# One stage for the norm and attention's projection, and six of sixteen drive products of the scan on GpSimd

## The diff under test

In the scan, six instead of five of the sixteen drive products are GpSimd's. The norm and the projection become one stage: it works on two images at once (one on partitions 0 to 63, the other on 64 to 127), keeps the normalized tokens on the chip for the projection, and still writes them to DRAM for the addition after attention. ScalarE takes over the bias, the scale and the casts of the split; the parts lie in a ring of four buffers; q is stored from the SyncE queue and k from the GpSimd queue, with one transfer for the three parts. Values are stored 9 wide, so that attention's weights of 32 columns for a tile run into the values of the tiles behind it; only nine of the output rows are stored. The bias of the values is added after attention.

```diff
-POOL_PAIRS = (1, 4, 7, 10, 13)
+POOL_PAIRS = (1, 4, 6, 9, 12, 14)
...
-def qkv(nc, sems, A):
...
+def norm_qkv(nc, sems, A):
+    N = 2 * NJ
+    done_by = [min((CH * (j + 1)) // KT, NKT) for j in range(NJ - 1)] + [NKT]
+    tiles_of = [range(a, b) for a, b in zip([0] + done_by, done_by)]
     last_rows = L - (NKT - 1) * KT
+    pieces = [(4, 0, done_by[4]), (6, done_by[4], NKT)]
     with ExitStack() as ctx:
         m = Place(nc, "qk", ctx, sems)
+        center, mean, eps = m.sb("center", [128, 128]), m.sb("mean", [128, 128]), m.sb("eps", [128, 1])
+        w, b, sc = m.sb("w", [128, 2 * C]), m.sb("b", [2 * C, 1]), m.sb("sc", [2 * C, 1])
+        wv, ident_f = m.sb("wv", [128, C]), m.sb("ident", [128, 128])
+        RX, RW, RP = 4, 3, 4
+        x, a2 = m.sb("x", [128, RX, CH]), m.sb("a2", [128, 2, LP])
+        sq, ln, rstd = (m.sb(n, [128, RW, CH]) for n in ("sq", "ln", "rstd"))
+        qk, rest = m.sb("qk", [2 * C, 2, 2, CH]), m.sb("rest", [2 * C, 2, 2, CH])
+        parts = m.sb("parts", [2 * C, RP, 2, 3, CH], BF16)
+        v = m.sb("v", [128, 2, 2, HEADS, NKT, HD + 1])
+        now, peak = m.sb("now", [128, N]), m.sb("peak", [128, 1])
         both, flag = m.sb("both", [1, 2]), m.sb("flag", [1, 1], I32)
+        ps_cen = [m.bank(f"ps_cen{i}") for i in range(2)]
+        ps_var = m.bank("ps_var")
+        ps_qk = ctx.enter_context(nc.psum_tensor("qk_ps_qk", [128, 2, 512], F32))
+        ps_v = ctx.enter_context(nc.psum_tensor("qk_ps_v", [128, 2, 512], F32))
         ps_peak = m.bank("ps_peak")
+        w_in, scaled, filled, v_filled = m.sem("w_in"), m.sem("scaled"), m.sem("filled"), m.sem("v_filled")
+        x_in = [m.sem(f"x_in{i}") for i in range(RX)]
+        q_out, k_out = [m.sem(f"q_out{i}") for i in range(RP)], [m.sem(f"k_out{i}") for i in range(RP)]
+        a2_out, v_out = m.sem("a2_out"), m.sem("v_out")
+        names = ("cen_mm", "squares", "var_mm", "lns", "rstds", "a2_done", "qk_mm", "qks", "firsts", "rests",
+                 "seconds", "thirds", "v_mm", "v_done")
+        (cen_mm, squares, var_mm, lns, rstds, a2_done, qk_mm, qks, firsts, rests, seconds, thirds, v_mm,
+         v_done) = (m.done(n, 4) for n in names)
         peaks, turned, flagged, stored = m.sem("peaks"), m.sem("turned"), m.sem("flagged"), m.sem("stored")
         block = ctx.enter_context(nc.Block())
+        NW = 16 * 10
+        def columns(n, s):
+            i, j = divmod(n, NJ)
+            b = i + 2 * s
+            return slice(b * L + j * CH, b * L + j * CH + CH)
+        def store(eng, n, t, sem):
+            thirds.wait(eng, n)
+            i, j = divmod(n, NJ)
+            for s in range(2):
+                first = (i + 2 * s) * HEADS
+                rows = A["qk_rows"][t][:, first:first + HEADS].rearrange("a h d t -> (h d) a t")
+                eng.dma_start(rows[:, :, j * CH:j * CH + CH], parts[C * t:C * t + C, n % RP, s, :, :]).then_inc(sem[n % RP], 16)
         @block.sync
         def _(sp):
+            for t, a in ((center, "c_center"), (mean, "c_mean"), (eps, "c_eps"), (b, "b_qk"), (sc, "c_qscale"),
+                         (ident_f, "c_ident")):
                 sp.dma_start(t[:], A[a]).then_inc(w_in, 16)
+            for s in range(2):
+                sp.dma_start(w[C * s:C * s + C, :], A["W_qk"]).then_inc(w_in, 16)
+                sp.dma_start(wv[C * s:C * s + C, :], A["W_v"]).then_inc(w_in, 16)
+            for n in range(N + 6):
+                if n < N:
+                    cen_mm.wait_free(sp, n, RX)
+                    for s in range(2):
+                        sp.dma_start(x[C * s:C * s + C, n % RX, :], A["t2"][:, columns(n, s)]).then_inc(x_in[n % RX], 16)
+                if n >= 6:
+                    i, j = divmod(n - 6, NJ)
+                    store(sp, n - 6, 0, q_out)
+                    for at, lo, hi in pieces:
+                        if at == j:
+                            v_done.wait(sp, n - 6)
+                            for s in range(2):
+                                sp.dma_start(A["vals"][(i + 2 * s) * HEADS:(i + 2 * s) * HEADS + HEADS, :, (HD + 1) * lo:(HD + 1) * hi].rearrange("h p n -> p h n"),
+                                             v[:, i, s, :, lo:hi, :].rearrange("p h t d -> p h (t d)")).then_inc(v_out, 16)
             sp.wait_ge(flagged, 4)
             sp.dma_start(A["masks_vanish"], flag[:]).then_inc(stored, 16)
             sp.wait_ge(stored, 16)
+            sp.wait_ge(v_out, 16 * 2 * 2 * len(pieces))
+            for i in range(RP):
+                sp.wait_ge(q_out[i], 32 * len(range(i, N, RP)))
         @block.tensor
         def _(pe):
+            for d in (cen_mm, var_mm, qk_mm, v_mm):
+                d.start(pe)
+            pe.wait_ge(w_in, NW)
+            pe.wait_ge(filled, 1)
+            for n in range(N + 3):
+                if n < N:
+                    pe.wait_ge(x_in[n % RX], 32 * (n // RX + 1))
+                    a2_done.wait_free(pe, n, 2)
+                    pe.matmul(ps_cen[n % 2][:, 0:CH], center[:], x[:, n % RX, :], start=True, stop=True).then_inc(cen_mm.sem, 1)
+                if 1 <= n <= N:
+                    u = n - 1
+                    squares.wait(pe, u)
+                    lns.wait_free(pe, u, 1)
+                    pe.matmul(ps_var[:, 0:CH], mean[:], sq[:, u % RW, :], start=True, stop=True).then_inc(var_mm.sem, 1)
+                if n >= 3:
+                    u = n - 3
+                    i, j = divmod(u, NJ)
+                    a2_done.wait(pe, u)
+                    qks.wait_free(pe, u, 1)
+                    for s in range(2):
+                        half = slice(C * s, C * s + C)
+                        mm = pe.matmul(ps_qk[:, s, 0:CH], w[half, :], a2[half, i, j * CH:j * CH + CH],
+                                       start=True, stop=True)
+                    mm.then_inc(qk_mm.sem, 1)
+                    v_done.wait_free(pe, u, 1)
+                    for g, t in enumerate(tiles_of[j]):
+                        for s in range(2):
+                            half = slice(C * s, C * s + C)
+                            mm = pe.matmul(ps_v[:, s, C * g:C * g + C], a2[half, i, KT * t:KT * t + KT], wv[half, :],
+                                           start=True, stop=True)
+                    mm.then_inc(v_mm.sem, 1)
+            pe.wait_ge(peaks, N + 1)
             pe.matmul(ps_peak[0:1, 0:2 * C], peak[:], ident_f[:], start=True, stop=True).then_inc(turned, 1)
+        @block.scalar
+        def _(act):
+            for d in (squares, lns, rstds, qks, firsts, seconds):
+                d.start(act)
+            act.preload_act_table_set("natural_log_exp_and_others")
+            act.wait_ge(w_in, NW)
+            act.wait_ge(scaled, 1)
+            for n in range(N + 5):
+                if n < N:
+                    cen_mm.wait(act, n)
+                    var_mm.wait_free(act, n, RW)
+                    act.activation(sq[:, n % RW, :], ps_cen[n % 2][:, 0:CH], ACT.Square).then_inc(squares.sem, 1)
+                if 1 <= n <= N:
+                    u = n - 1
+                    var_mm.wait(act, u)
+                    rstds.wait_free(act, u, RW)
+                    act.activation(ln[:, u % RW, :], ps_var[:, 0:CH], ACT.Ln, bias=eps[:]).then_inc(lns.sem, 1)
+                    lns.wait(act, u)
+                    a2_done.wait_free(act, u, RW)
+                    act.activation(rstd[:, u % RW, :], ln[:, u % RW, :], ACT.Exp, scale=-0.5).then_inc(rstds.sem, 1)
+                if 3 <= n < N + 3:
+                    u = n - 3
+                    qk_mm.wait(act, u)
+                    rests.wait_free(act, u, 2)
+                    act.wait_ge(peaks, max(u - 1, 0))
+                    act.activation(qk[:, u % 2, :, :], ps_qk[:, :, 0:CH], ACT.Identity, bias=b[:],
+                                   scale=sc[:]).then_inc(qks.sem, 1)
+                    qks.wait(act, u)
+                    for o in (q_out, k_out):
+                        act.wait_ge(o[u % RP], 32 * (u // RP))
+                    act.activation(parts[:, u % RP, :, 0, :], qk[:, u % 2, :, :], ACT.Copy).then_inc(firsts.sem, 1)
+                if 4 <= n < N + 4:
+                    u = n - 4
+                    rests.wait(act, u)
+                    act.activation(parts[:, u % RP, :, 1, :], rest[:, u % 2, :, :], ACT.Copy).then_inc(seconds.sem, 1)
         @block.vector
         def _(dve):
+            for d in (a2_done, rests, thirds, v_done):
                 d.start(dve)
+            dve.memset(a2[:, :, L:LP], 0.0).then_inc(filled, 1)
+            dve.wait_ge(w_in, NW)
+            dve.tensor_tensor(b[:], b[:], sc[:], ALU.mult).then_inc(scaled, 1)
+            for n in range(2, N + 6):
+                if n < N + 2:
+                    u = n - 2
+                    i, j = divmod(u, NJ)
+                    rstds.wait(dve, u)
+                    squares.wait(dve, u)
+                    dve.tensor_tensor(a2[:, i, j * CH:j * CH + CH], ps_cen[u % 2][:, 0:CH], rstd[:, u % RW, :],
```

(132 more changed lines are left out.)

## The computation

```python
h = tok(x)
h = _layernorm(h + mamba_block(h))
h = _layernorm(h + experts(h))          # the stage before the change
h = _layernorm(h + attention(h))        # its norm of the input and its projection are changed
h = _layernorm(h + top_half_ffn(h))

def attention(x):                        # 8 heads of 8 channels
    qkv = x @ W_qkv + b_qkv              # q, k, v
    attn = softmax(q * SCALE @ k.T + block_mask)   # the mask is 0 or -1000
    return attn @ v

def selective_scan(u, dt, A, Bm, Cm, D): # 128 channels x 32 states
    h = exp(dt * A) * h + dt * Bm * u    # step by step over the tokens
    y = (h * Cm).sum(states) + u * D
```

## The kernel as it stood

| what | before |
| --- | --- |
| median of 3 runs | 5376.9 us (5375.57 to 5382.34) |
| the profiled execution's own time | 5373.53 us |
| span of its profile | 5371.9 us, mean granted TensorE clock 0.835 |
| busy share of the span | TensorE 79%, VectorE 74%, ScalarE 57%, GpSimd 35% |
| GpSimd's products with C in the scan, from 700 to 1700 us | 339 (sixteen in a part) |
| last VectorE operation of the experts | starts at 2379.33 us, 0.56 us long |
| first and last VectorE operation of the norm | start at 2398.80 and 2421.67 us |
| first projection result on VectorE | at 2443.11 us; the next ones 6.4 us apart as a rule |

### Profiler output for the unedited kernel

One profiled execution on the slowest core, in us unless ns is written; L12 is line 12 of the kernel. 1 busy time (PEld: TensorE's weight loads), 2 busy tenths in 40 slices (PEclk: granted clock), 3 DMA queues, 4 the chain that ended last, 5 costly groups with the idle time before them and its releaser, 6 DMA issues. The chain is left out here.

```text
span 5371.9 us, 88804 instructions
## 1 busy us (share of the span) xinstructions
PE 4266.8 (79%) x24208; PEld 1340.5 (25%) x24208; DVE 3966.8 (74%) x4656; ACT 3048.6 (57%) x6198; POOL 1879.9 (35%) x1858
## 2 busy tenths in 40 slices
PE   5856677777777775986579999999999999999657
PEld 1223111111111122434422222222222222222222
DVE  2458799999999932654498888888888888887124
ACT  2457455555555545120048777777777777787434
POOL 0022799999999921011002121111121121121131
PEclk9988566666666687995579999999999999999888
DMA  5356211111111021024412222222222222221342
GB/s 113 86 156 236 61 42 42 41 32 37 41 42 41 29 77 44 21 57 121 137 33 51 50 50 50 50 44 43 43 50 50 50 50 49 45 48 29 91 119 54
DMA packets 209174, 336.83 MB, mean 63 GB/s; under 512 B 77010, under 2 KB 164988, under 8 KB 207996
## 3 DMA queue, kind: packets, MB, share of 16 engines
q1 hardware_dynamic: 148664, 237.91, 18.4%
q0 software_dynamic: 51680, 88.47, 6.1%
q10 hardware_dynamic: 8420, 5.42, 0.4%
HBM read 212.96 MB, written 117.76 MB: 62 GB/s over the span
## 5 line engine op out<-in xcount | busy, mean ns | idle before, releaser
L1832 DVE TENSOR_REDUCE sb_att_pm<-att_ps_m 128x2 f32<-128x784 f32 (+10 forms) x1920 | 1873.3, 1026 | 384.5 <-PE att_ps_m L1791 327.4
L1814 ACT ACTIVATE sb_att_prob<-att_ps_s 128x448 f32<-128x448 f32 (+5 forms) x3744 | 1701.1, 535 | 593.3 <-PE att_ps_s L1762 512.0
L1857 POOL DMA_DIRECT2D mid_att<-sb_att_o x896 | 448.1, 501 | 2141.4 <-ACT sb_att_o L1821 2013.5
L1762 PE MATMUL att_ps_s<-sb_att_qb,sb_att_kb 64*128 64x448 bf16 (+5 forms) x3744 | 926.2, 355 | 135.8 <-issue 56.7
L1777 PE MATMUL att_ps_o<-sb_att_prob,sb_att_vh 128*32 128x448 f32 (+5 forms) x7488 | 1003.4, 542 | 0.0
L914 DVE TENSOR_TENSOR_SCAN sb_scan_h<-scan_ps_dt,sb_scan_last,sb_scan_drive 128x448 f32<-128x448 f32 x896 | 963.7, 1131 | 0.0
L946 POOL TENSOR_TENSOR sb_scan_ch<-sb_scan_h,sb_scan_mid 128x896 f32<-128x896 f32 x448 | 921.1, 2078 | 8.3 <-DVE sb_scan_h L914 7.7
L878 ACT ACTIVATE scan_ps_dt<-scan_ps_dt,sb_scan_a_neg 128x448 f32<-128x448 f32 x896 | 506.6, 604 | 587.6 <-PE scan_ps_dt L852 587.6
L1791 PE MATMUL att_ps_m<-sb_att_kb,sb_att_qb 64*128 64x392 bf16 (+10 forms) x3840 | 621.6, 353 | 145.0 <-DVE sb_att_pm L1832 83.6
L1762 PEld LDWEIGHTS att_ps_s<-sb_att_qb,sb_att_kb 64*128 64x128 bf16 x3744 | 275.9, 93 | 982.4 <-ACT sb_att_prob L1814 870.8
L852 PE MATMUL scan_ps_dt<-sb_scan_dtq,sb_scan_sel 96*128 96x448 bf16 x896 | 364.0, 503 | 193.6 <-DVE sb_scan_h L914 193.6
(11 more groups left out here) (260 smaller groups left out, 3847.6 us busy)
## 6 DMA issues: line engine op xcount, KB each, us to landing
sb_att_qb<-mid_q_rows SPq DMA_DIRECT2D x768, 49.0 KB
sb_scan_mid<-mid_mamba SPq DMA_DIRECT2D x28, 896.0 KB
mid_mamba<-sb_inp_res POOLq DMA_DIRECT2D x28, 672.0 KB, 6.2
mid_dt_parts<-sb_inp_parts POOLq DMA_DIRECT2D x28, 672.0 KB, 6.4
sb_att_kb<-mid_k_rows SPq DMA_DIRECT2D x128, 147.0 KB
mid_att<-sb_att_o POOLq DMA_DIRECT2D x896, 15.8 KB
sb_norm_o<-mid_att SPq DMA_DIRECT2D x84, 168.0 KB
mid_vals<-sb_qk_v SPq DMA_DIRECT2D x4, 3200.0 KB
```

The lines of the kernel that those rows point to most:

```text
L1762: mult = pe.matmul(ps_s[s][:, live:CH], kb2[rows, p, k0:k0 + KT], qb2[rows, p, q0 + live:q0 + CH], start=True, stop=lo >= hi)
L1814: act.activation(prob[:, s, kt % 4, live:CH], ps_s[slot(p, tile, NT, NS)[0]][:, live:CH], ACT.Exp).then_inc(exps.sem, 1)
L1832: dve.tensor_reduce(pm[:, h, t, 2 * k:2 * k + 2], ps_m[s][:, :, 0:w], AX_X, ALU.max).then_inc(max_read.sem, 1)
L1857: pool.dma_start(A["att"][bass.ds(n * 4 + k, 1), :, c * CH:c * CH + CH].rearrange("g r t -> (g r) t"), o4[32 * k:32 * k + HD + 1, bank, :] ...
```

## Expected

VectorE was taken to bound the scan and TensorE at its lower clock the projection. Savings of 20 (scan), 109 (norm and projection) and 5 us (attention) from 5377 gave 5243 us, range 5195 to 5290.

## On the chip

Change in run time: -2.3%.

The changed kernel takes 5255.17 us (median of 4 runs, 5248.83 to 5258.15) against 5377.95 us before (median of 4): ratio 0.977, 95% interval 0.9756 to 0.9783, about 123 us less.

What follows compares the result with a forecast made beforehand.

Steps and rivals of the forecast that it cites:

- The scan: Scan, bound by VectorE: moving one drive product to GpSimd levels both at 45.3 us, gaining about 20 of 30 us.
- The discount: Scan: only about 20 of 30 us expected, since two level engines cannot hide each other's jitter.
- The rival for the scan: Scan: GpSimd keeps waiting 0.72 us per product, costing 118 us; with a 12 us stage step, 5417 us; slower 0.03.
- the step that failed: Merged norm and projection: TensorE 9.5 to 12 us at low clock, ScalarE and VectorE 6 at higher; 8 on average.
- perhaps 9.5: Merged stage: us per step at the low clock if the two images' 64-row matmuls overlap, against about 12 otherwise.
- The sum of the stage: Experts' end to attention's start: 112 us of steps plus 40 for loads, filling and draining, 152 from 261; gain about 109.
- Attention: Attention's inner loop: shorter loads of values, not waited for before, counted as a gain of 5 us.

## Looking back

### Why the prediction was right in total and wrong about the step

**The main cause.** The kernel is 123 us faster because three things left the path, and two stages became one. One drive product of sixteen moved from VectorE, which was full (busy 295 of 300 us), to GpSimd, which had room (275 of 300): alone that gave 31.8 us (5348.7 against 5380.5; the scan in the trace shrank by 28). The bias of the values left the projection, where it was a matmul of one row and 37% of TensorE's time per step: alone 45 us (5335.3). Values 9 instead of 32 wide gave 20 us more (5315.7 with both). Norm and projection as one stage on two images, with the other division of work and the buffers that came with it, gave the remaining 26 to 29 us. So of the 91 us between the experts and attention about 40 belong to the bias, 25 to the width of the values and 26 to the merging, by the traces of these kernels (304.4, 264.8, 239.4 and 213.3 us).

**The scan: mechanism right, term too small.** I read 46.4 us of VectorE's work and 43.2 of GpSimd's in the 47.2 us that one image's part of a chunk takes, saw that moving one product makes the two level, and took 20 of 30 us because neither could hide the other's jitter any more. The scan shrank by 28.8 us in the trace, nearly all of 28 x 1.09 = 30.5. The discount was not needed: VectorE stood idle 0.6 us in all before its 896 scans after the change, and GpSimd's own idle time fell instead. The products are made three pairs ahead of the scans that use them; that this distance is what held the jitter is my reading, and no run varies it.

**The rival for the scan.** It said that GpSimd would keep waiting 0.72 us at each product, 118 us on 168 of them (0.72 x 168 is in fact 121). That wait was slack: GpSimd came early and waited for VectorE's scan to free a slot. After the change its idle time before a product was 51.7/168 = 0.31 us. Here an engine's wait for the engine that sets the pace shrank when it was given more to do; it was not a price of each operation.

**The merged stage: the step that failed.** The prediction said the step would be TensorE's, 9.5 to 12 us at its lower clock, or ScalarE's and VectorE's 5 to 6 us at the higher, and took 8 on average. In the middle of the stage it is about 9.7 us, and neither of the two sets it. TensorE's work in a step is 6.6 us, not 9.5 to 12, in a stretch with a granted clock of 0.65. The values cost 1.65 us a step (23.1/14) instead of the 4.6 that I carried over, and the queries and keys 1.57 instead of 3.7, mainly because the two images' 64-row matmuls run side by side: at a granted clock of 0.50 four records for both images take 1.87 us, as two records for one image did before (1.86). The Trainium skill, in "TensorE: Matmul & The Clock Gate" (Part 3: Packing small matmuls), says that small matmuls on distinct row groups run at the same time; this trace agrees, with those 1.87 us. The prediction had this only as "perhaps 9.5", and there too high: its own terms with both halved give 3.7/2 + 4.6/2 + 3.8 = 8.0. Two smaller shares go on top: part of the stage ran at the higher clock, and without the bias matmuls between them the values' matmuls cost one image less as well (48.3 us for all of them against 64.0, when the bias was taken out alone).

What sets the step is an order across the engines. VectorE copies a step's values behind the normalization of a later chunk, a difference and a maximum; the normalization needs ScalarE's logarithm and exponential, which need the variance and centering matmuls, which TensorE does after the values' matmuls, which wait for the copy. The ring is 9.3 us in the timeline of a step, of which TensorE's matmuls at the lower clock are 4.9. With the copies moved ahead of the normalization and nothing else, the waits for them fell from 36 to 6 us and the kernel to 5235.5 us, 20 us lower. TensorE then waits for its tokens instead, 32 us in all, which SyncE loads only behind the stores of older chunks. I had added up the work of each engine and did not follow the one buffer of the values round the engines; busy shares (57, 41 and 41 of 90 us) show only that some such ring is there, the timeline shows which.

**The sum of the stage.** From the experts to attention's first operation on ScalarE I expected 152 us; it is 167.5, from 2354.9 us, when the last operation of the experts ends, to 2522.4 us. So 94 instead of 109 us came of it. From the first values' matmuls of the stage to the last (2386.5 to 2499.5 us) the thirteen steps take 113 us. Eleven of them take 7.3 to 11.6 us each, in the ring or with a wait for tokens on top; the last two, when no new tokens come in, take about 4. That is 8.7 us on average where I had taken 8: 9 us of the miss, and the other 6 or 7 lie in filling and draining. The two misses of the step had opposite signs, a TensorE cost that was too high and a ring that was not seen. That an average of 8 us came so near is luck.

**Attention: term not there.** I counted 5 us for shorter loads of values. From its first matmul to its last output attention takes 2345.0 instead of 2346.2 us: its loop did not wait for those loads, as the prediction itself had noted. And 2.8 us were lost before its first matmul; SyncE takes 2.4 us longer to issue the first loads, those of k above all (below).

The total of 5243 us was 12 us low: 9 us too little for the scan, 15 too much for the stage, 4 too much for attention's loop and 3 for its first loads make 13, and the rest is the spread of a few us between executions. So it is near partly because a term that was too small stood against terms that were too large.

### What to carry to other kernels

Where two engines share a kind of work and one is full, moving one unit gave nearly its whole duration (28.8 of 30.5 us), though it left both busy 98% of their time; that work was made three steps ahead of its use, which may be why. In a new pipeline over in-order engines, add up the work of each engine, and then follow each single buffer from its writer to its reader and back through everything that stands before them in their engines' order: here that ring was 9.3 us where the busiest engine had 6.6. Do the same for a queue that issues loads behind stores: once the ring was shortened, the wait for tokens loaded behind stores was the next. When a merge of stages brings other edits with it, put those into the old stages first: here they were 65 of the 91 us, and the merging, with the rest of the edits, 26.

### What the runs showed of the hardware

Behind a wait the work itself can be slower. In the kernel with the copies of the values moved ahead, a centering matmul of 128 x 448 took 0.99 us at 2392.16 us, and 1.86 us directly behind a wait of 4.92 us for its tokens; the granted clock was 1.00 and 0.50 of full speed there, the two levels of TensorE's clock (2.4 and 1.2 GHz). Behind the three later waits for tokens (4.57, 11.57 and 10.92 us) it took 1.86 us again. A wait is not the only way there: the projection before the change had 0.50 from 2443 to 2527 us while TensorE was busy 80.5 of 84 us. TensorE's timeline in the kernel with the copies moved ahead:

```profile
2392.16 0.99 PE L1514 MATMUL qk_ps_cen<-sb_qk_x,sb_qk_center 128*128 128x448 f32 x2 [0.92 <-DVE sb_qk_a L1604]
...
2401.62 1.86 PE L1514 MATMUL qk_ps_cen<-sb_qk_x,sb_qk_center 128*128 128x448 f32 x2 [4.92 <-DMA sb_qk_x<-mid_t]
```

The parts of k lie outermost in DRAM after the change, and attention's first load of three parts takes SyncE 0.87 us to issue where it took 0.30; a load of one part takes 0.33, about as before (0.30). Its queue after the change, and then before, three parts and one part:

```profile
2542.46 0.87 SPq L1784 DMA_DIRECT2D sb_att_kb<-mid_k_rows  x1
...
2545.44 0.33 SPq L1784 DMA_DIRECT2D sb_att_kb<-mid_k_rows  x1
```

```profile
2661.60 0.30 SPq L1704 DMA_DIRECT2D sb_att_kb<-mid_k_rows  x1
...
2663.33 0.30 SPq L1704 DMA_DIRECT2D sb_att_kb<-mid_k_rows  x1
```

The next load of three parts took 0.74 us, so the price is not a fixed one. At attention's start, where the loads are waited for, SyncE's first twelve row loads and six k loads go out in 8.5 instead of 6.1 us.

And half the bytes did not land in half the time. The stores of the values in two pieces, in runs of 612 and of 288 bytes, by the transfers of the changed kernel from 2400 to 2525 us (KB each, us from issue to landing):

```profile
mid_vals<-sb_qk_v SPq DMA_DIRECT2D x4, 612.0 KB, 8.4
...
mid_vals<-sb_qk_v SPq DMA_DIRECT2D x4, 288.0 KB, 7.3
```

The Trainium skill, in "DMA: Bandwidth & Descriptors" (Specifications), asks for 512 bytes or more in a run for the full rate. The two rows point the same way, but other transfers ran beside both, and a part of each transfer's time that does not depend on its size would look the same, so they do not prove it.
